# The convolutions' second layer as fp32r products of operands split in two

## Time and profile before

| | before |
|---|---|
| time, median of 3 | 1803.92 us (1803.67 to 1804.39) |
| profiled execution: its time, its span | 1808.21 us, 1806.2 us |
| TensorE busy, share of the span | 1677.1 us, 93% |
| VectorE, ScalarE, GpSimd busy | 870.8, 509.7, 330.8 us |
| counting loop, 0 to 300 us: TensorE busy | 284.65 us |
| start of the first convolution, 300 to 345 us: TensorE busy | 35.67 us |
| first layer's up and down, 345 to 408 us: TensorE busy | 62.80 of 63 us |
| middle layer's up and down, 482 to 545 us: TensorE, VectorE, ScalarE busy | 62.80, 40.32, 19.54 us |
| second matrix: recorded matmuls, mean of one | 240, 592 ns |
| ScalarE on one tile of 1,024 hidden columns (L1175) | 1.24 us |
| VectorE on one tile of 1,024 hidden columns (L1072) | 1.23 us |
| basis matrices: one load, to landing | 2,048 KB, 7.9 us |
| weights of a convolution: one load, to landing | 2,048 KB, 11.8 us |

### The profile page before, as it was taken

How to read it: one execution, slowest core, us unless ns; L and a number is a source line. 1 busy time by engine, 2 the same in 40 slices (tenths; PEclk the granted TensorE clock), 3 DMA queues, 4 the chain that set the end, 5 groups by cost and what they waited for, 6 DMA issues and landing times. The chain is left out here.

```text
span 1806.2 us, 21900 instructions
## 1 busy us (share of the span) xinstructions
PE 1677.1 (93%) x8752; PEld 1168.5 (65%) x8752; DVE 870.8 (48%) x1964; ACT 509.7 (28%) x890; POOL 330.8 (18%) x258
## 2 busy tenths in 40 slices
PE   8999997999999998998997999689999999997897
PEld 6766665745546447777775967478766555545784
DVE  7764677434374365642455154657331013375601
ACT  1220125434324413113462166132111111121320
POOL 0000003504215002323340235013300000222220
PEclk9999998999999998998998999769999899899899
DMA  6667775534003003303000100013021010302200
GB/s 225 218 249 256 294 276 203 172 140 146 1 1 118 1 0 105 135 0 112 1 2 27 68 1 2 0 47 123 1 71 75 0 59 0 88 0 99 93 1 29
DMA packets 44175, 155.35 MB, mean 86 GB/s; under 512 B 5894, under 2 KB 9290, under 8 KB 38716
## 3 DMA queue, kind: packets, MB, share of 16 engines
q1 hardware_dynamic: 42718, 152.44, 24.0%
q10 hardware_dynamic: 1356, 1.51, 0.4%
HBM read 141.87 MB, written 12.07 MB: 85 GB/s over the span
## 5 line engine op out<-in xcount | busy, mean ns | idle before, releaser
L463 PE MATMUL PS<-hot_src,hot_dst 128*125 128x447 bf16 (+5 forms) x1570 | 222.4, 301 | 5.8 <-DVE hot_src L282 5.8
L463 PEld LDWEIGHTS PS<-hot_src,hot_dst 128*125 128x125 bf16 x1570 | 181.3, 138 | 64.4 <-issue 22.3
L64 PE MATMUL PS<-part_w_high,part_x_high 128*128 128x512 f32 (+1 forms) x392 | 149.1, 380 | 4.3 <-DVE all_X L1418 2.3
L64 PE MATMUL PS<-part_w_low,part_x_high 128*128 128x512 f32 (+1 forms) x392 | 147.6, 376 | 0.0
L64 PE MATMUL PS<-part_w_high,part_x_low 128*128 128x512 f32 (+1 forms) x392 | 147.0, 375 | 0.0
L1499 POOL TENSOR_TENSOR part_w_low<-all_W,part_w_high 128x2048 fp32r<-128x2048 f32 x19 | 89.6, 4719 | 298.7 <-ACT part_w_high L1494 298.7
L64 PE MATMUL PS<-all_W,part_h_columns 128*125 128x512 f32 x240 | 105.2, 593 | 1.0 <-POOL part_h_columns L1022 1.0
L64 PE MATMUL PS<-all_W,part_hidden_columns 128*125 128x512 f32 x240 | 105.0, 592 | 0.0
L280 DVE TENSOR_SCALAR hot_dst<-iota,ids 128x625 bf16<-128x625 f16 x157 | 59.8, 381 | 60.6 <-PE PS L463 60.4
L64 PEld LDWEIGHTS PS<-part_w_high,part_x_high 128*128 128x128 f32 x392 | 75.2, 192 | 19.5 <-issue 3.2
L64 PE MATMUL PS<-relation_counts,part_gated 125*128 125x313 f32 x320 | 84.6, 426 | 0.0
(11 more groups left out here) (414 smaller groups left out, 3088.9 us busy)
## 6 DMA issues: line engine op xcount, KB each, us to landing
all_W<-in_basis SPq DMA_DIRECT2D x32, 2048.0 KB, 7.9
all_W<-in_L_gnn_mw SPq DMA_DIRECT2D x6, 2048.0 KB, 11.8
all_W<-in_L_ffn_W_exp SPq DMA_DIRECT2D x8, 1024.0 KB, 6.8
all_W<-in_L_ffn_experts SPq DMA_DIRECT2D x8, 1024.0 KB, 7.1
all_W<-in_lora_fc SPq DMA_DIRECT2D x8, 1024.0 KB, 9.4
mixed_dram<-all_W SPq DMA_DIRECT2D x2, 2048.0 KB, 16.7
all_W<-mixed_dram SPq DMA_DIRECT2D x2, 2048.0 KB, 9.1
late<-in_L_gnn_cw SPq DMA_DIRECT2D x3, 1024.0 KB, 5.2
```

What stands on the lines that cost most here:

```text
L64: last = pe.matmul(out, lhsT, rhs, start=(n == 0), stop=(n == len(pairs) - 1))
L463: return pe.matmul(PS[0:P, bank, at:at + end - first], hot_dst[:, slot, m * P:(m + 1) * P], hot_src[:, slot, first:end], start=(c == first ...
```

```diff
-    MIX_AFTER = (13, 18, 27, 30) + (35, 39, 44, 48, 53, 57, 61) + (66, 72, 76, 80, 84, 88, 92) + \
-                (97, 101, 106, 110, 115, 119, 123) + (128, 132, 136, 140, 144)
+    MIX_AFTER = (13, 18, 27, 30) + (35, 39, 44, 48, 53, 57, 61) + (66, 70, 75, 79, 84, 88, 92) + \
+                (97, 101, 106, 110, 115, 119, 123) + (127, 131, 135, 138, 142)
     TURN_AFTER = (21, 22, 23, 24, 25)
     ROWS_AT = (14, 16, 18, 20, 22)
     EXTREMES_AT = (44, 46, 48, 50, 52)
     CASTS_AFTER = 5
 
 
-    SHIFT_HALF = 12
-    SHIFT_AT = (56, 79, 82)
-    SHIFT_TURN, SHIFT_SPREAD = 68, 71
+    SHIFT_HALF = 10
+    SHIFT_AT = (56, 69, 71)
+    SHIFT_TURN, SHIFT_SPREAD = 58, 59
...
-def load_conv(sp, b, t, slot, done, layer, with_rows=True):
-
-    W = b.W[slot]
-    sp.dma_start(W[:, 0:K * D2].rearrange("p (k n) -> p k n", k=K),
+def load_conv(sp, b, t, slot, done, layer):
+
+    sp.dma_start(b.W[slot][:, 0:K * D2].rearrange("p (k n) -> p k n", k=K),
                  t[f"L0_gnn_mw1_{layer}"].rearrange("(k p) n -> p k n", p=128)).then_inc(done, 16)
-    sp.dma_start(W[:, K * D2:].rearrange("p (k n) -> p k n", k=2 * K),
+    sp.dma_start(b.U[slot][:, 0:4 * K], t[f"conv_columns{layer}"]).then_inc(done, 16)
+    if layer == 0:
+        load_conv_second(sp, b, t, slot, done, layer)
+        return 3
+    return 2 + load_conv_rows(sp, b, t, slot, done, layer)
+
+
+def load_conv_second(sp, b, t, slot, done, layer):
+    sp.dma_start(b.W[slot][:, K * D2:].rearrange("p (k n) -> p k n", k=2 * K),
                  t[f"L0_gnn_mw2_{layer}"].rearrange("(k p) n -> p k n", p=128)).then_inc(done, 16)
-    sp.dma_start(b.U[slot][:, 0:4 * K], t[f"conv_columns{layer}"]).then_inc(done, 16)
-    return 3 + (load_conv_rows(sp, b, t, slot, done, layer) if with_rows else 0)
...
         low = (weights_low, weighted_low)
-    H1 = b.sb("hidden_rows", [128, TILES, D2])[0:P, :, :]
+    with nc.sbuf_tensor(f"{b.part}_below", [128, TILES, D2], F32R), \
+            nc.sbuf_tensor(f"{b.part}_hidden_high", [128, TILES, D2], F32R) as hidden_high:
+        pass
+
+    H1_columns = b.sb("hidden_rows", [128, TILES, D2])
+    H1 = H1_columns[0:P, :, :]
     flat = b.sb("hidden_columns", [128, TILES * D2])
-    H2T = flat[:, 0:2 * K * NODES].rearrange("p (k n) -> p k n", k=2 * K)
+    hidden_parts = [part[:, :, :].rearrange("p m (k n) -> p m k n", k=2 * K) for part in (hidden_high, high)]
+    PASSES = ((0, 0), (0, 1), (1, 0))
...
+
+            self.w2, self.w2_high = W[:, K * D2:], b.halves_of_W[1 - slot]
+            self.w2_low = b.halves_of_W[slot]
             self.b1, self.b2 = V[0:P, 0:D2] if layer else first_bias[0:P, :], V[0:P, D2:D2 + D]
...
+            self.w2_in = (self.loaded, self.loads) if layer == 0 else (self.S["w2_in"], 16)
...
+                    sp.wait_ge(*L.before.at("down", TILES))
+                    load_conv_second(sp, b, t, L.slot, S["w2_in"], L.layer)
                     sp.wait_ge(*L.before.at("x_rows", TILES))
                 else:
...
+            sp.wait_ge(*layers[-1].at("down", TILES))
+            load_first_experts(sp, b, t, 1 - layers[-1].slot, b.experts_late, "L0_ffn_W_exp", 2, 4)
...
+                for m in range(TILES):
+                    pool.wait_ge(*L.at("mid_turned", m + 1))
+                    pool.memset(H1_columns[:, m, :].rearrange("p (k n) -> p k n", k=2 * K)[:, :, P:], 0.0
+                                ).then_inc(A["hidden_padding"], 1)
...
+                    dve.wait_ge(*L.at("w2_high", n + 1))
+                    dve.tensor_tensor(L.w2_low[:, n * D:(n + 1) * D], L.w2[:, n * D:(n + 1) * D],
+                                      L.w2_high[:, n * D:(n + 1) * D].bitcast(F32), ALU.subtract).then_inc(A["w2_low"], 1)
+
+                def hidden_low(m):
+                    dve.wait_ge(*L.at("hidden_high", m + 1))
+                    dve.tensor_tensor(hidden_parts[1][:, m, :, :].rearrange("p k n -> p (k n)"), H1_columns[:, m, :],
+                                      hidden_high[:, m, :].bitcast(F32), ALU.subtract).then_inc(A["hidden_low"], 1)
+
                 if layer == 0:
...
                     dve.scalar_tensor_tensor(b.nmr[:, m:m + 1], b.mv[:, m, 0:1], -1.0, b.rstd[:, m:m + 1], ALU.mult, ALU.mult
                                              ).then_inc(A["mid_nmr"], 1)
+                    if m >= 2:
+                        hidden_low(m - 2)
+                hidden_low(TILES - 2)
                 if layer == 0:
                     dve.wait_ge(S["rows_in"], 16 * 2)
                 for m in range(TILES):
+                    if m == 1:
+                        hidden_low(TILES - 1)
                     if layer == 0:
...
+                        if layer == 0:
+                            act.wait_ge(b.mixed_stored, 16)
+                    act.activation(L.w2_high[:, n * D:(n + 1) * D], L.w2[:, n * D:(n + 1) * D], ACT.Copy
+                                   ).then_inc(A["w2_high"], 1)
                 act.wait_ge(L.loaded, L.loads)
 
                 def hidden_columns(m):
 
                     act.wait_ge(*L.at("mid_turned", m + 1))
                     for k in range(2 * K):
-                        act.activation(H2T[:, k, m * P:(m + 1) * P], PS[:, 4 + k // 4, (k % 4) * P:(k % 4 + 1) * P], ACT.Relu,
-                                       bias=L.cols["b"][:, k:k + 1], scale=L.cols["g"][:, k:k + 1]).then_inc(A["hidden"], 1)
+                        act.activation(H1_columns[:, m, k * 128:k * 128 + P], PS[:, 4 + k // 4, (k % 4) * P:(k % 4 + 1) * P],
+                                       ACT.Relu, bias=L.cols["b"][:, k:k + 1], scale=L.cols["g"][:, k:k + 1]
+                                       ).then_inc(A["hidden"], 1)
+                    act.wait_ge(*L.at("hidden", 2 * K * (m + 1)))
+                    act.wait_ge(*L.at("hidden_padding", m + 1))
+                    act.activation(hidden_parts[0][:, m, :, :].rearrange("p k n -> p (k n)"), H1_columns[:, m, :], ACT.Copy
+                                   ).then_inc(A["hidden_high"], 1)
 
                 for m in range(TILES):
-                    tile_root(act, b, S, "mid", m)
+                    tile_root(act, b, A, "mid", m, layer * TILES)
                     act.wait_ge(*L.at("mid_nmr", m + 1))
                     act.activation(H1[:, m, :], H1[:, m, :], ACT.Identity, bias=b.nmr[:, m:m + 1], scale=b.rstd[:, m:m + 1]
...
-                    pe.wait_ge(*L.at("hidden", 2 * K * (m + 1)))
+                    pe.wait_ge(*L.at("hidden_high", m + 1))
+                    pe.wait_ge(*L.at("hidden_low", m + 1))
+                    if m == 0:
+                        pe.wait_ge(*L.at("w2_high", 2 * K))
+                        pe.wait_ge(*L.at("w2_low", 2 * K))
                     if m >= 2:
                         pe.wait_ge(*(L.at("x_rows", m - 1) if layer == 0 else (S["down_out"], m - 1)))
-                    accumulate(pe, PS[0:P, 6 + m % 2, :], [(tile_of(H2T, k, m), L.w2[:, k, :]) for k in range(2 * K)]
-                               ).then_inc(A["down"], 1)
+                    w2 = (L.w2_high, L.w2_low)
+                    accumulate(pe, PS[:, 6 + m % 2, :], [(hidden_parts[h][:, m, k, :], w2[w][:, k * D:(k + 1) * D])
+                                                         for k in range(2 * K) for h, w in PASSES]).then_inc(A["down"], 1)
 
...
             for e in range(1, E):
+                if e == 2:
+                    act.wait_ge(b.experts_late, 16 * 2)
...
+
+        with nc.sbuf_tensor("W0_first", [128, 2 * K * D], F32), nc.sbuf_tensor("W0_second", [128, 2 * K * D], F32R) as second_0, \
+                nc.sbuf_tensor("W1_first", [128, 2 * K * D], F32), nc.sbuf_tensor("W1_second", [128, 2 * K * D], F32R) as second_1:
+            self.halves_of_W = (second_0, second_1)
```

More of the change, by code:

```diff
@@ L578, in row_stats, with tile_stats, begin_stats, end_stats @@
     dve.wait_ge(S[tag + "_rstd"], 1)
[L581 to L587, removed]
+def tile_stats(dve, b, S, tag, m, views, past=0):
+    begin_stats(dve, b, S, tag, m, views, past)
+    end_stats(dve, b, S, tag, m, past)
+def begin_stats(dve, b, S, tag, m, views, past=0):
     for h, view in enumerate(views):
         dve.bn_stats(b.stats[:, m, h, :], view).then_inc(S[tag + "_stats"], 1)
-    dve.wait_ge(S[tag + "_stats"], len(views) * (m + 1))
+    dve.wait_ge(S[tag + "_stats"], len(views) * (past + m + 1))
     dve.bn_aggr(b.mv[:, m, :], b.stats[:, m, 0:len(views), :].rearrange("p h s -> p (h s)")).then_inc(S[tag + "_aggr"], 1)
-    dve.wait_ge(S[tag + "_aggr"], m + 1)
+    dve.wait_ge(S[tag + "_aggr"], past + m + 1)
     dve.tensor_scalar(b.var[:, m:m + 1], b.mv[:, m, 1:2], 1e-5, None, ALU.add).then_inc(S[tag + "_var"], 1)
-def end_stats(dve, b, S, tag, m):
-    dve.wait_ge(S[tag + "_root"], m + 1)
+def end_stats(dve, b, S, tag, m, past=0):
+    dve.wait_ge(S[tag + "_root"], past + m + 1)
     dve.reciprocal(b.rstd[:, m:m + 1], b.root[:, m:m + 1]).then_inc(S[tag + "_rstd"], 1)
-    dve.wait_ge(S[tag + "_rstd"], m + 1)
-def tile_root(act, b, S, tag, m):
```

(40 more changed lines are left out.)

## The result

The changed kernel takes 1791.36 us (median of 6 runs, 1787.90 to 1799.83) against 1803.8 us before (6 runs): ratio 0.9932, 95% interval [0.9908, 0.9955], 12.4 us by the medians. The profiled execution took 1799.83 us, its span is 1798.0 us, with a mean granted clock of 0.938; before it was 1806.2 us with 0.941. Single executions of one kernel differ by up to 10 us with that clock (of 23 later runs of the kernel before, one at 0.952 took 1797.03 us, one at 0.943 took 1807.60), and the profiled execution of the changed kernel is the longest of its six, so stages are compared in the traces and whole times by medians.

What follows compares the result with a forecast made beforehand. TensorE was taken to set the time in the convolution stages. From 1803.9 us, 14.6 for the convolutions and 3 for the counting loop were subtracted, giving 1786.3, say 1787 us; range 1780 to 1795.

Steps and rivals of the forecast that it cites:

- 14.6 us from the convolutions: Convolution stages: 15.4 us kept from faster second-matrix tiles, less 0.8 us for VectorE in the second layer.
- 3 us from the counting loop: Counting loop: 3 us taken of the 4.6 us that the mixing matmuls stood waiting for the shift's extremes.
- TensorE binds, and a tile falls from 6.87 to 5.59 us: Second matrix of the convolutions: TensorE sets the time; 24 fp32r products save 1.28 us a tile, 19.2 us for 15.
- The first tile's gain is lost to the Relu pieces: After each layer's first tile, transposes wait for ScalarE's Relu pieces; 12 x 1.28 = 15.4 us stay.
- VectorE binds in the middle layer and takes 0.8 us: Second layer's output tiles: VectorE needs 6.3 us a tile against TensorE's about 6.0; 0.8 us taken off.
- The splitting of the weights goes beside the sums, where both engines have room: Aggregation sums of the convolutions: splitting the weights fits beside them, both engines having room; no cost was taken off.
- the late loads of the weights: Convolutions: the late loads were said to have tens of us.
- The rival, slower because copy and subtraction of the hidden columns stand before each tile: Second matrix: copy and subtraction, some 1.2 us each, delay every tile; 17 us more, about 1821 us; slower given 0.03.

## Why the prediction held in the total and missed in two of its terms

The forecast was 1787 us (1780 to 1795), as 14.6 us from the convolutions and 3 us from the counting loop; measured were 1791.36 us, against 1803.8 before. That the range held is luck: each part alone, in a run of its own, gave 2.3 us in place of 14.6 and 8.1 in place of 3, so one term was far too high and the other too low.

**The main cause of the measured outcome.** The gain of 12 us is for two thirds the counting loop's: its constants alone, in the kernel before, took 1794.76 us, 8.1 us less (interval 4.7 to 9.9). The convolutions' part alone took 1800.63 us, 2.3 us less with an interval that includes none, although its second matrix is 15.0 us faster in the trace. What eats those 15 us is where the second weights' low part is subtracted: in the loop over the ratios, on VectorE, beside GpSimd's two steps of the same loop. With the eight subtractions alone moved out of that loop, in front of the first matrix's tiles, where GpSimd is idle for all but the first two, the kernel took 1781.24 us, 21.7 us less than before and some 10 us less than the change as it was.

**TensorE binds, and a tile falls from 6.87 to 5.59 us: right.** The 24 matmuls of a tile measured 5.68 us from the first to the transposes behind them. The second matrix went from 36.49 to 31.49 us in each layer.

**The first tile's gain is lost to the Relu pieces: right.** The transposes behind the first tile now wait 1.08 to 1.09 us for ScalarE in each layer, so that of 6.4 us a layer 5.0 are kept; 15.4 us were forecast for all three, 15.0 measured.

**VectorE binds in the middle layer and takes 0.8 us: hardly.** The second matrix took the same 31.49 us there as elsewhere; the only trace of it is 0.34 us more before the next sums (19.28 against 18.94 us), where 0.8 were forecast.

**"The splitting of the weights goes beside the sums, where both engines have room": the step that failed.** I counted room by engine and left out that engines can slow each other. A subtraction of 128 x 512 elements with both operands in SBUF takes 0.69 us alone and, in the middle layer, 1.25 to 1.39 us beside GpSimd, and GpSimd's multiplication goes from 0.74 to 0.87 up to 1.16 to 1.32 us. Each piece of the loop then takes 2.1 to 2.2 us on both engines without a gap, eight of them 17 us, and TensorE ends its sums before them. It waits 2.95, 3.45 and 3.48 us before the first matrix, 9.9 us in all against 1.0 before. That it is the meeting of the two engines and not the amount of work was shown by putting two reductions from PSUM, 0.88 us a piece, in the same place: GpSimd stayed at 0.74 to 0.87 us, the waits at 0.6 us, the time at 1783.76 us. The same sentence of the forecast gave the late loads of the weights tens of us; that held, as no wait of TensorE on a transfer is in the list from 300 to 682 us.

The Trainium skill's page "SBUF — State Buffer", section "Who interferes with whom", says that a VectorE instruction with two SBUF inputs contends with a GpSimd instruction that reads SBUF, and that one with at most one SBUF input does not outside the two-port modes. By that rule the subtraction must meet GpSimd and the reduction must not; the traces agree, with 1.25 to 1.39 against 0.69 us for the one and 0.88 us for two of the other with GpSimd unchanged. For VectorE's two-port modes the same section of the Trainium skill adds that whoever issues first gets the shared ports for the whole instruction and the other blocks. The trace of this pair reads much like that: GpSimd's addition, started at 441.72 us, kept its 0.87 us, and the subtraction, started 0.02 us later, took 1.39; GpSimd's multiplication, started at 442.54 us while the subtraction still ran, took 1.32. By their lengths alone the three would take 2.30 us one after another, and they ended 2.14 us after the first had begun, so they hardly overlapped.

**A gap costs more than its length: left out of both terms.** Behind such a gap the granted clock was 0.50 (1.2 GHz) for some 5 us, and the first matrix took 41.03 instead of 38.42 us in the middle layer of the changed kernel. In the three layers the sums grew by 8.9 us and the first matrix behind the gap by 6.9 us, 15.9 together by the unrounded numbers. In the counting loop the same omission made the gain too small: I took 3 us of a wait of 4.57 us, but all of it went, and with it 1.57 us in the half of the mixing behind it, which ran at a granted clock of 0.52. The 40 matmuls behind that half took 5.59 us, as elsewhere. That is 6.1 us by the trace; the whole loop gave 7.9 us by the trace and 8.1 by the medians, and of the rest 0.9 us was there before anything that was changed. The Trainium skill's page "TensorE: Matmul & The Clock Gate", Part 1, has the clock fall to 1.2 GHz when the engine has been idle; the traces agree where it fell, with 0.50 after 3.45 us without work. But it doesn't fall each time: in the run of the convolutions' part alone, with the same gap of 3.48 us, the granted clock stayed at 1.00 in the middle layer, and the first matrix took 38.35 us. And it fell behind the gap of 2.95 us of the changed kernel's first layer, where the first matrix took 40.05 us.

**The rival, slower because copy and subtraction of the hidden columns stand before each tile: did not happen.** ScalarE's copy takes 1.06 us and VectorE's subtraction 1.2 us a tile, both while TensorE works on an earlier tile; no wait of TensorE on them is in the lists.

What stays open: how much of the counting loop's 8.1 us the shift's earlier place gives and how much the mixing's, since the two were not run apart; by the trace 6.1 us belong to the shift's wait and the slow half behind it. And why the same gap lowers the clock in one layer and not in another: the runs show that it does, not why.

## What to carry to other kernels

Before work is put into the idle time of VectorE, look at what GpSimd does in that stretch and where both operands lie: a subtraction of two SBUF tensors cost up to twice its time here and lengthened GpSimd's multiplication by about half, and the chain that both served was TensorE's next input. The same eight subtractions, spread over the first matrix that follows, where GpSimd is mostly idle, cost TensorE no wait: 1781.24 us instead of 1791.36.

Price a wait of TensorE of the size seen here with what its clock may take behind it, when it is made as well as when it is removed: 1.6 to 2.7 us on top of waits of 2.95 to 3.48 us in five layers of six, nothing in the sixth, and 1.6 us on top of 4.57. And when a change has two parts, run each alone: here the part that the change is named after gave 2.3 of the 12 us.

## What the runs showed of the hardware that was not expected

The same gap of 3.47 to 3.48 us before the same matmuls lowered the granted clock in two layers of one execution (the convolutions' part alone) and not in the third: 39.99, 38.35 and 40.04 us for the first matrix.

The meeting of the two engines cost each of them: VectorE's subtraction went from 0.69 to 1.25 us or more, GpSimd's multiplication from about 0.8 to 1.2 us, in alternation for eight pieces, while GpSimd's addition in the same loop kept its 0.84 to 0.88 us.

VectorE's instructions of that loop with one operand in PSUM and one in SBUF (312 or 314 columns, 0.47 to 0.48 us) kept their time beside GpSimd in all traces.
